# Two-layer sequence kernel: three cells in flight, the experts in a lane of their own, step sizes by Softplus

## What was changed

- Cell buffers and their semaphores are tripled (`SIDES = 3`).
- Router, ranking, experts and store leave lane "one" for a lane "two". The buffers they shared with the state stage and the feed-forward get separate storage (`eh_t`, `h_t`, `dt`, two halves of `ze` and `res`; the feed-forward now lies in `hb`); the experts sum into `acc` alone, and a stage "total" adds the residual.
- The step sizes are one Softplus activation for each of the two channel halves; the stages sp_u and sp_z are gone.
- In the last sequence alone, TensorE sums the states by products with the identity into `attn_out`, where GpSimd did it.
- The first weight loads are divided between two queues, ahead of the bulk loads of ScalarE's queue; one Exp is issued on ScalarE at the start.
- START and PLACES are new for all engines.

```diff
+SIDES = 3
-LAYER1 += [("inproj",), ("conv",), ("xc",), ("bcdt",), ("bc",), ("sp_u",), ("sp_z",)]
-LAYER1 += [("state", _k) for _k in range(NS // 2)]
+LAYER1 += [("inproj",), ("conv",), ("xc",), ("bcdt",), ("bc",), ("dtx",)]
+for _k in range(NS // 2):
+    LAYER1 += [("state", _k)] + ([("sum", _k - 1)] if _k else [])
+LAYER1 += [("sum", NS // 2 - 1)]
...
-LAYER1 += [("ffn_out",), ("router",), ("rank",)]
+LAYER1 += [("ffn", 0), ("ffn", 1), ("ffn_t", 0), ("ffn_t", 1), ("ffn_out",)]
+EXPERTS = [("router",), ("rank",)]
 for _e in range(EX):
-    LAYER1 += [("weights", _e), ("expert", 2 * _e), ("expert", 2 * _e + 1)] + ([("expert_y", _e - 1)] if _e else [])
-LAYER1 += [("expert_y", EX - 1), ("store",)]
+    EXPERTS += [("weights", _e), ("expert", 2 * _e), ("expert", 2 * _e + 1)] + ([("expert_y", _e - 1)] if _e else [])
+EXPERTS += [("expert_y", EX - 1), ("total",), ("store",)]
...
-        x_in = sb("x_in", [P, 2, HALVES, D])
+        x_in = sb("x_in", [P, SIDES, HALVES, D])
...
-        dt = gate
+        dt = sb("dt", [P, CH, L])
...
-        fx, fw = work[:, 0, :, :], work[:, 1, :, :]
+        fx, fw = (hb[:, i, :, :, :].rearrange("p c j t -> p (c j) t") for i in range(2))
...
-        eh_t = hb[:, :, :, :, :].rearrange("p a c j t -> p a (c j) t")[:, :, 0:2, :]
+        eh_t = sb("eh_t", [P, 2, 2, L])
...
+            def state_sum(b, k):
+                if b == NSEQ - 1:
+                    pe.wait_ge(*hc_done.at(b, k))
+                    if k == 0:
+                        pe.wait_ge(s_out, len(OUT_LIST))
+                    for j in range(2):
+                        mm = pe.matmul(attn_out[:, :].rearrange("p (c t) -> p c t", c=CH), ident[:, :], hb[:, k % 2, :, j, :], start=(k == 0 and j == 0), stop=(k == NS // 2 - 1 and j == 1))
+                    mm.then_inc(s_summed, 1)
...
+            first = [(raw_wq[:, 0, :, :], t["b_wq"][:, 0, :, :]), (raw_we_t(0), t["b_we_t"][:, 0, :]), (cols[:, :], t["cols"]), (ewb[:, :], t["ew"].partition_broadcast(P)), (ident[:, :], t["ident"])]
...
+            for dst, src in first:
+                act.dma_start(dst, src).then_inc(s_first, 16)
             for dst, src in more:
                 act.dma_start(dst, src).then_inc(s_more, 16)
             act.wait_ge(s_memset, SETUP_POOL)
+            act.activation(veps["end"][:, :], half_neg[:, :], ACT.Exp)
...
             def bcdt(b):
                 ready(act, b, "dt")
-                past(act, acc_done, b - 1, EX)
+                past(act, dtx_done, b - 1)
                 o = bank(b, "dt")
                 for m in range(CH):
-                    act.activation(sp_max[:, m, :], o[:, m * L:(m + 1) * L], ACT.Relu, bias=col("dt_b", m))
-                for m in range(CH):
-                    last = act.activation(sp_abs[:, m, :], o[:, m * L:(m + 1) * L], ACT.Abs, bias=col("dt_b", m))
-                last.then_inc(sp_abs_done.of(b), 1)
-
-            def sp_u_(b):
-                act.wait_ge(*sp_abs_done.at(b))
-                act.activation(sp_u[:, :, :], sp_abs[:, :, :], ACT.Exp, scale=-1.0).then_inc(sp_u_done.of(b), 1)
-
-            def sp_z(b):
-                act.wait_ge(*sp_steps.at(b, 2))
-                act.activation(sp_abs[:, :, :], sp_u[:, :, :], ACT.Square).then_inc(sp_z_done.of(b), 1)
+                    last = act.activation(dt[:, m, :], o[:, m * L:(m + 1) * L], ACT.Softplus, bias=col("dt_b", m))
+                last.then_inc(dt_done.of(b), 1)
...
             def z_t(b):
                 ready(act, b, "zt")
                 if b:
-                    ready(act, b - 1, ("f1", 1))
-                    ready(act, b - 1, ("h", 2 * EX - 1))
-                    ready(act, b - 1, "rt")
+                    ready(act, b - 1, "in1")
+                if b >= 2:
+                    ready(act, b - 2, ("h", 2 * EX - 1))
+                    ready(act, b - 2, "rt")
...
-            def sp_ratio(b):
-
-                dve.wait_ge(*sp_u_done.at(b))
-                dve.tensor_scalar(sp_p[:, :, :], sp_u[:, :, :], 2.0, None, ALU.add).then_inc(sp_steps.of(b), 1)
-                dve.wait_ge(*sp_steps.at(b, 0))
-                dve.reciprocal(sp_p[:, :, :], sp_p[:, :, :]).then_inc(sp_steps.of(b), 1)
-                dve.wait_ge(*sp_steps.at(b, 1))
-                dve.tensor_tensor(sp_u[:, :, :], sp_u[:, :, :], sp_p[:, :, :], ALU.mult).then_inc(sp_steps.of(b), 1)
-
-            def sp_series(b):
-                dve.wait_ge(*sp_z_done.at(b))
-                dve.tensor_scalar(sp_p[:, :, :], sp_abs[:, :, :], c4, None, ALU.mult).then_inc(sp_steps.of(b), 1)
-                for j, (cc, by) in enumerate(((c3, sp_abs), (c2, sp_abs), (c1, sp_abs), (c0, sp_u))):
-                    dve.wait_ge(*sp_steps.at(b, 3 + j))
-                    dve.scalar_tensor_tensor(out=sp_p[:, :, :], in0=sp_p[:, :, :], scalar=cc, in1=by[:, :, :], op0=ALU.add, op1=ALU.mult).then_inc(sp_steps.of(b), 1)
-                dve.wait_ge(*sp_steps.at(b, 7))
-                past(dve, dtx_done, b - 1)
-                past(dve, da_done, b - 1, NS // 2 - 1)
-                dve.tensor_tensor(dt[:, :, :], sp_p[:, :, :], sp_max[:, :, :], ALU.add).then_inc(sp_steps.of(b), 1)
...
+            def total(b):
+                dve.wait_ge(*ffn_done.at(b))
+                dve.wait_ge(*acc_done.at(b, EX - 1))
+                dve.tensor_tensor(acc[:, :, :], acc[:, :, :], res[:, b % 2, :, :], ALU.add).then_inc(total_done.of(b), 1)
...
             def state(b, k):
+                if b == NSEQ - 1:
+                    return
                 pool.wait_ge(*hc_done.at(b, k))
```

More of the change, by code:

```diff
@@ L87 @@
 FOLD += [("bias_end",), ("w12",), ("bias_ff",)] + [("dt_fold", _k) for _k in range(CH)] + [("consts",)]
-LANES = {"fold": FOLD, "cell": CELL, "side": SIDE, "raw": RAW, "one": LAYER1}
+LANES = {"fold": FOLD, "cell": CELL, "side": SIDE, "raw": RAW, "one": LAYER1, "two": EXPERTS}
 ON = {
@@ L92 @@
     "tensor": "fold bias bias_end w12 bias_ff dt_fold table prep_t q k v max rows score values post_b post_a ctx node aproj values_a gather wo_y ab_t ff_y "
-              "z_t inproj bcdt state x2 h_t ffn ffn_out router expert expert_y",
+              "z_t inproj bcdt state sum x2 h_t ffn ffn_out router expert expert_y",
     "scalar": "table prep_t q k v rows exp out ctx node aproj values_a gather ab_t "
-              "z_t inproj xc bcdt sp_u sp_z state h_t ffn ffn_t router expert",
+              "z_t inproj xc bcdt state h_t ffn ffn_t router expert",
     "vector": "fold bias bias_end w12 bias_ff dt_fold consts prep_stats prep_apply top post_b post_a end_y end_apply end_x wo_y wo_apply ff_y ff_apply "
-              "n0_stats n0_apply n1_stats n1_apply n2_stats n2_apply inproj conv xc bc sp_u sp_z state y x2 ffn ffn_t ffn_out router rank expert expert_y",
-    "gpsimd": "consts prep_root xn_bo end_root end_scale wo_root ab_t ff_root att n0_root n1_root n2_root n0_apply conv sp_z state x2",
+              "n0_stats n0_apply n1_stats n1_apply n2_stats n2_apply inproj conv xc bc state y x2 ffn ffn_t ffn_out router rank expert expert_y total",
+    "gpsimd": "consts prep_root xn_bo end_root end_scale wo_root ab_t ff_root att n0_root n1_root n2_root n0_apply conv dtx state x2",
 }
 START = {
[L104 to L108, removed]
+    "fold": [451612, 580746, 638183, 710412, 739786, 756409, 869722, 1076155],
+    "cell": [83, 24286, 48519, 72773, 96992, 121248, 145454, 169691],
+    "side": [1608, 25834, 49977, 74233, 98489, 122729, 146959, 171189],
+    "raw": [631, 24863, 49100, 73322, 97589, 121822, 146029, 170256],
+    "one": [34, 24253, 48447, 72723, 96956, 121178, 145329, 168739],
+    "two": [0, 24235, 48451, 72714, 96923, 121156, 145650, 165592],
 }
@@ L112 @@
         "fold": [],
-        "cell": [68174, 82726, 84167, 91015, 91603, 100872, 101384, 105280, 105663, 107035, 107446, 110241, 112882],
+        "cell": [53390, 84980, 86050, 94565, 95115, 100161, 100891, 102751, 105043, 109818, 109953, 113552, 114151],
         "side": [],
-        "raw": [-48917, 84772, 90413, 91029, 94019, 102637, 106170, 106182, 109209, 109418, 113774],
-        "one": [128385, 128386, 131772, 140479, 144344, 150387, 150394, 151522, 152367],
+        "raw": [-42211, 87750, 87768, 91696, 98876, 101942, 105682, 107687, 111874, 113217, 114618],
@@ L117 @@
+        "one": [],
+        "two": [130150, 132398, 132906, 144749, 148679, 149035, 149528, 149537, 154254],
     },
     "tensor": {
-        "fold": [-403747, -395267, -391652, -375844, -370205, -362216, -360287, -354669, -354153, -351873, -351770, -348353, -342342, -340691,
-            -340678, -338939, -332663, -332237],
-        "cell": [74476, 76471, 82872, 85100, 86383, 87361, 87673, 89908, 89918, 90875, 91190, 91504, 91995, 92601, 93747, 94917, 94918, 95231, 95251,
[4 rows of a table removed]
-        "side": [77881, 83737, 90853, 92399, 96277, 96572, 100269, 101952, 106403, 107714, 111900, 112071],
@@ L127 @@
[L127 to L131, removed]
```

(137 more changed lines are left out.)

127 lines of the change are left out of this document (57 added, 70 removed), and 8 rows, old and new, of the table PLACES.

## The computation

```
xn = layernorm(x)
x  = x + attention_block(xn) + cell(xn)     # attention: 16 heads of 8, plus a position bias
                                            # cell: 6 nodes in turn, each a softmax attention with 8 heads of 16
xn = layernorm(x)
x  = x + state_space_block(xn) + experts(xn)

# state_space_block: in-projection, causal convolution, silu, then
dt = softplus(dt @ dt_proj_w + dt_proj_b)   # 256 channels x 256 steps
h  = exp(dt * A) * h + dt * B * x           # 16 states for each channel, step by step
y  = sum(h * C) + D * x                     # times silu(z), out-projection, norm, gelu feed-forward
# experts: softmax router, the best 2 of 8, silu feed-forward each (all 8 computed, weighted)
```

## The kernel as it stood

| | |
|---|---|
| median of 3 runs | 1542.31 us (1540.31 to 1546.71) |
| profiled execution | 1546.52 us, span 1544.7 us |
| TensorE (PE) busy | 1225.9 us, 79% |
| VectorE (DVE) busy | 1049.2 us, 68% |
| ScalarE (ACT) busy | 725.9 us, 47% |
| GpSimd (POOL) busy | 273.5 us, 18% |
| mean granted TensorE clock | 0.897 of full |

### Its profile

One profiled execution on the slowest core, in us unless ns is written; L12 is line 12 of the kernel. 1 busy time (PEld: TensorE's weight loads), 2 busy tenths in 40 slices (PEclk: granted clock), 3 DMA queues, 4 the chain that ended last, 5 costly groups with the idle time before them and its releaser, 6 DMA issues.

```text
span 1544.7 us, 27405 instructions
## 1 busy us (share of the span) xinstructions
PE 1225.9 (79%) x10568; PEld 837.5 (54%) x10568; DVE 1049.2 (68%) x1613; ACT 725.9 (47%) x1292; POOL 273.5 (18%) x277
## 2 busy tenths in 40 slices
PE   4777877778976898789977898788977897779228
PEld 3554444346853576356844576456844675348117
DVE  2343255876689676967689667967698667966864
ACT  1233444555454644555554544555554544453322
POOL 1000010221113110221013110321013110321250
PEclk9799898789998999789988999799998998799559
DMA  5330010011210211011210211012111120002002
GB/s 200 62 38 2 12 42 28 1 26 39 73 32 15 46 50 59 1 25 46 66 32 15 50 59 46 1 26 56 56 32 26 39 70 32 15 8 85 28 0 72
DMA packets 109583, 62.25 MB, mean 40 GB/s; under 512 B 71248, under 2 KB 91504, under 8 KB 109456
## 3 DMA queue, kind: packets, MB, share of 16 engines
q1 hardware_dynamic: 108448, 56.95, 14.1%
q10 hardware_dynamic: 1008, 3.54, 0.6%
HBM read 53.36 MB, written 6.59 MB: 39 GB/s over the span
## 4 chain that ended last, share of the span: by engine, by line
PE 57%; DVE 23%; ACT 10%; issue 7%; DMA 2%; POOL 1%; SPq 0%; DVEq 0%; ACTq 0%; POOLq 0%
PE strips L810 8%; PE strips L795 7%; PE ps L989 7%; PE ps L977 7%; DVE hb L1458 6%; PE attn_out L823 5%; ACT probs L1082 5%; DVE rowmax_B L1311 4%; DVE hb L1453 3%; PE ps L743 3%; PE attn_out L830 2%; PE ps L752 2%; DVE work L1425 2%; PE ps L841 2%; DVE rowmax_A L1311 2%
## 5 line engine op out<-in xcount | busy, mean ns | idle before, releaser
L1082 ACT ACTIVATE probs<-strips 128x2048 f32<-128x2048 f32 x128 | 240.1, 1876 | 133.2 <-PE strips L810 132.9
L1311 DVE TENSOR_REDUCE rowmax_B<-strips 128x8 f32<-128x2048 f32 x96 | 219.7, 2289 | 71.0 <-PE strips L795 70.5
L1458 DVE TENSOR_TENSOR_SCAN hb<-da,hb 128x1024 f32<-128x1024 f32 x64 | 153.3, 2395 | 2.2
L810 PE MATMUL strips<-qs_b,ks_b 32*128 32x256 f32 x1536 | 128.7, 455 | 32.0 <-ACT probs L1082 29.9
L1544 DVE SCALAR_TENSOR_TENSOR work<-hb,ps 128x512 f32<-128x512 f32 x128 | 87.1, 685 | 91.9 <-ACT hb L1212 91.4
L795 PE MATMUL strips<-ks_b,qs_b 32*128 32x256 f32 x1536 | 122.2, 436 | 33.6 <-ACT probs L1082 20.9
L989 PE MATMUL ps<-ze,w_e 128*128 128x256 f32 x512 | 129.4, 388 | 2.6 <-DVE work L1544 2.1
L1212 ACT ACTIVATE hb<-ps 128x512 f32<-128x512 f32 x128 | 75.8, 597 | 107.4 <-PE ps L989 105.3
L977 PE MATMUL ps<-w_e,work 128*128 128x128 f32 x1024 | 125.2, 276 | 0.2 <-DVE work L1544 0.2
L977 PEld LDWEIGHTS ps<-w_e,work 128*128 128x128 f32 x1024 | 122.2, 192 | 5.2 <-DVE work L1544 2.9
L1171 ACT ACTIVATE da<-gate,a_neg 128x255 f32<-128x255 f32 x256 | 108.2, 496 | 34.3 <-DVE hb L1458 28.6
(11 more groups left out here) (238 smaller groups left out, 1952.8 us busy)
## 6 DMA issues: line engine op xcount, KB each, us to landing
w_e<-in_w_e SPq DMA_DIRECT2D x128, 256.0 KB, 3.1
qs_a<-a_scr SPq DMA_DIRECT2D x8, 512.0 KB, 4.6
ks_a<-a_scr SPq DMA_DIRECT2D x8, 512.0 KB, 5.4
pos<-t_scr SPq DMA_DIRECT2D x8, 264.0 KB, 10.8
a_scr<-qkv_a SPq DMA_DIRECT2D x16, 128.0 KB, 3.6
qs_b<-maxrow_B SPq DMA_DIRECT2D x96, 4.0 KB
x_in<-in_x SPq DMA_DIRECT2D x8, 128.0 KB, 3.3
a_scr<-ks_a SPq DMA_DIRECT2D x2, 512.0 KB, 6.0
```

The source lines that it names most:

```text
L810: mm = pe.matmul(o, strip(ks, b, kind, g, j, kc * P, P), strip(qs, b, kind, g, j, 0, L), start=True, stop=True)
L1082: act.activation(probs[:, group % 2, :, :, :].rearrange("p h a b -> p (h a b)"), strips[:, :], ACT.Exp).then_inc(s_exp, 1)
L1311: dve.tensor_reduce(out=rowmax[kind][:, b % sides_n, k % 2, :, :], in_=strips[:, :].rearrange("p (h q t) -> p h q t", h=4, q=2), axis=AX, ...
L1458: dve.tensor_tensor_scan(flat_h, flat_a, flat_h, 0.0, ALU.mult, ALU.add).then_inc(scan_done.of(b), 1)
```

## Timing with the edit

Run time went down by 5.1%.

The new kernel takes 1464.09 us (1463.21 to 1467.15, 4 runs) against 1544.51 us before: the ratio is 0.9489, with an interval of 0.9466 to 0.9513, so some 80 us less. The profiled execution has a span of 1461.7 us.

The account below looks back on a forecast made before the run. TensorE was taken to carry the steady stretch, and one sequence alone to set the time at the end. Step sizes 8, experts 10, start 4 and steady stretch 20 sum to 42 us off 1542: 1500 us, range 1465 to 1533.

Parts of the forecast that it names:

- The end: Last sequence, running alone and setting the time: about 8 us from the step sizes, 10 us from experts in another lane.
- 8 us from the step sizes: Last sequence, chain from 1436.1 to 1447.7 us: Softplus leaves two passes and perhaps two table loads, about 8 us saved.
- 10 us from experts beside the feed-forward: Last sequence after 1493.6 us: experts in another lane fill part of 16.6 us before the router, 10 us (5 to 15).
- The start: TensorE waits for the last of nine loads until 15.2 us; two queues and later bulk loads should give 4 us.
- The steady stretch: 160 to 1300 us, TensorE carrying the kernel: an eighth of its idle time back, 20 us, the least certain term.
- no TensorE work goes away: Steady stretch: the change removes no TensorE work, so the 20 us gain there comes only from idle time.
- an eighth of TensorE's idle time: Steady stretch: if an eighth of 27 idle us in 190 returns, 1.8% of 1140 us, 20 us.
- a third cell gives the queue more to choose from: Steady stretch: the reason given for TensorE's short waits in an in-order queue shrinking, in the 20 us term.
- VectorE's loss of 8 us a sequence: Steady stretch: VectorE loses some 8 us of work a sequence; noted without a term in the sum.
- The rival: Strips' chain: sixteen table loads (20.5 us) delay softmax exponentials, TensorE stalls a little more, 1556 us; slower given 0.10.

## Review

### Why the time fell by twice what was forecast

Forecast were 42 us, measured some 80 (1544.5 to 1464.1 us). The main cause, shown: Softplus takes 8.4 us of work a sequence from VectorE, and the new order turns that into a shorter period, the time from one sequence's entry into the second layer to the next one's; neither does it alone. With Softplus alone in the old order the kernel took 1513.1 us (before 1545.1) and the period fell only to 169.7 us (171.5). With the new order and buffers but the old step sizes it took 1551.9 us, at a period of 174.1 us. With Softplus and the new order on the old storage it took 1491.0 us, at 164.5 us, and the whole change takes 1464.1, at 162.2 us.

When VectorE's nine passes were put back into the new kernel as work that no other instruction waits for, it took 1525.6 us: 61 of the 88 us between the whole change (1464.1) and the change with the old step sizes (1551.9). So VectorE's work at that place, not the turns between ScalarE and VectorE, carries the larger part. The other 26 us came when the passes were the old step sizes again, by turns with ScalarE's: there ScalarE stood 7.7 us a period for the last passes, with the next row maxima and exponentials behind that wait in its list. One rival is left: the passes stood ahead of the state stage and delayed it, so VectorE's time as such is not told from that delay.

Point by point, as the prediction put it:

- *The end: 8 us from the step sizes and 10 us from experts beside the feed-forward.* Right in sum, partly by luck: from the last sequence's entry into the second layer to the end it is 17.4 us less (122.3 to 105.0). The step sizes gave more, 9.4 us: the way from projection to decay fell from 11.6 to 2.2 us, since one of two table loads hides in a wait. The experts amid the feed-forward gave less: from the state stage's output `u` to the end it is 6.1 us less (51.1 to 45.0).
- *A term that the prediction did not have: the last period, from the seventh sequence's entry into the second layer to the eighth's.* It is 11.6 us shorter (141.1 to 129.6). With Softplus and the new order on the old storage it is 131.9 us, so most of this does not need the experts' own lane. What makes it was not taken apart.
- *The start: 4 us from loads on two queues.* Wrong. TensorE starts at 7.4 us, not 15.2, but its second set of weights is in the bulk loads and lands at 18.8 us, and its list has that set ahead of the first input; at the first score products 0.6 us are left, and the first sequence reaches the second layer 1.6 us later than before.
- *The steady stretch: no TensorE work goes away, and an eighth of TensorE's idle time, 20 us, comes back because a third cell gives the queue more to choose from.* This is the step that failed, in size and in reason. Six periods gave 55.6 us. TensorE's idle time in a period fell by 6.0 us (27.1 to 21.1), more than a fifth, and its busy time, put at no gain, by 3.2 us (144.4 to 141.1). The third cell was not the reason: with two sets of cell buffers the new kernel took 1467.5 us, as with three; the lists are fixed before the run, so a third cell gives TensorE nothing to choose from. And VectorE's loss of 8 us a sequence was noted but got no term in the sum, and no reason for that was given. VectorE was busy 140.6 of 190 us, but its room is not where it is needed: with its passes put back, TensorE waited 3.0 and 2.6 us at two places in every period.
- *The rival: sixteen table loads delay the exponentials, and the new order stalls TensorE a little more.* The loads came, two in each sequence of 1.28 us, but ScalarE's busy time hardly grew (725.9 to 727.2 us), since six activations a sequence became two. TensorE's waits for the exponentials over 800 us were 26.6 us, before 29.7, and its idle time fell.

The 3.2 us of busy time in each period, for the same products, go with the granted clock, which in the steady stretch rose from 0.93 to 0.96. Why it rose is not shown: with Softplus alone TensorE idled 116 of 800 us, before 127, at a clock of 0.92.

Open: the last 27 us, between Softplus with the new order on the old storage (1491.0) and the whole change (1464.1), come with lane, separate buffers, sums on TensorE, divided loads and the earlier start of the last sequence together. They were not tried one by one. By the chain the sums are not it: from the last scan product's start to `cv` it is 3.7 us with TensorE and 3.9 with GpSimd. The split between Softplus and order also depends on which is added first, and the old stages stood in the new order at places chosen by hand.

### What to carry to other kernels

In a kernel of fixed interleaved instruction lists, taking work from an engine that is 75% busy can be worth nearly its whole length in every period (here 7.8 of 8.4 us), but only once the order is fitted to it (in the old order 1.8 us): judge a smaller stage with the old order and with a new one. To see whether the waits of a chain or the engine's work at that place bind, put the work back so that nobody waits for its output; to tell the work from the delay of what stands behind it, put it at other places too, which was not done here. Loads that let the first product start early gained almost nothing here, where the next products' data lay in the bulk loads and the list had those products next.

### What the runs showed of the hardware

Switching ScalarE between Softplus and Exp cost one table load of 1.28 us here and no more: Softplus ends at 1369.92, the load at 1371.22, and Exp starts at 1371.24. The Trainium skill, "ScalarE: Activation LUTs", section "What ACT_TABLE_LOAD costs", has 1283 ns for the load and a drain of some 1380 ns beside it; the trace agrees with the first (17 loads of 1283 ns) and shows no drain between these two activations. A Softplus of 128x256 from PSUM takes as long as the Relu that it replaced: 0.84 us for two.
